# A two-layer vision tower on one core: slots of 64 rows, norms tile by tile, residuals on TensorE, experts in pairs

### What does this kernel compute?

```python
h = concat([cls_tok, patches(x) @ tok_W.T + tok_b])                 # [32, 17, 64]
h = h + lambda_attn(layernorm(h))    # softmax over tokens of k; lam = sm^T v; batch norm of lam; q @ bn
h = h + slice_attn(layernorm(h))     # 8 heads: softmax onto 64 slices, attention among slices, back, W_out
h = h + causal_attn(layernorm(h))    # relu(q k^T) masked, divided by row counts, @ v @ Wo
h = h + moe(layernorm(h))            # 16 experts, hidden 128, every expert on every token, top 2 weighted:
                                     # (silu(x @ w1[e]) * (x @ w2[e])) @ w3[e] * dispatch[:, e]
```

### What was edited?

Tiles keep six images, but lie in two slots of 64 rows with three images (51 rows) each, so that per-image products become 64x64 quadrants. The norm is taken tile by tile, by one instruction with two scalars a tile, reads the residual sum from PSUM, and its mean and variance in the third norm are taken in the slice pipeline. The residual sums of both attentions are made by TensorE (a product with the identity into the accumulating bank). In the slice attention the maximum is subtracted by TensorE, and the masking of the token products goes to GpSimd. The operands of the token products aren't split into parts. Down products come for two experts on two column halves, their results are weighted and summed by VectorE and GpSimd, and a closing product adds the two halves. The core of the diff:

```diff
@@ embedding (TensorE) @@
-                    mm_(bank[2][0:D, :], tokwT[:, k - 1, :], pixT[:, (k - 1) % 2, :], k == 1, k == NCH).then_inc(s["tok_ps"], 1)
+                    for t in range(NT):
+                        for a in range(halves[t]):
+                            last = mm_(bank[3][slot_rows(a), t * D:(t + 1) * D], half_tile(pixT[:, (k - 1) % 2, :], t, a), tokwT[:, k - 1, :],
+                                       False, k == NCH and t == NT - 1 - a)
+                    last.then_inc(s["tok_ps"], 1)
@@ norms and residuals @@
-                nc.vector.tensor_tensor(xc[:, :, :], h[:, :, :], lmv[:, :, 0:1].to_broadcast([R, NT, D]),
-                                        ALU.subtract).then_inc(s["ln_cen"], 1)
-                nc.vector.tensor_tensor(xn[:, :, :], xc[:, :, :], rstd[:, :].unsqueeze(2).to_broadcast([R, NT, D]),
-                                        ALU.mult).then_inc(s["ln_xn"], 1)
+                for t in range(lo, hi):
+                    nc.vector.tensor_scalar(xn[:, t, 0:kept], src[:, t, 0:kept], lmv[:, t, 0:1], rstd[:, t:t + 1],
+                                            ALU.subtract, ALU.mult).then_inc(s["ln_xn"], 1)
-            def residual(k, ps):
-                nc.vector.tensor_tensor(h[:, :, :], h[:, :, :], ps[...], ALU.add).then_inc(s["h_upd"], 1)
+            def tokens_kept(layer):
+                mm_(bank[RESIDUAL_BANK[layer]][:, 0:NT * D], ident[:, :], h[:, :, :].rearrange("p t d -> p (t d)"), True, False)
@@ slice attention @@
-                    nc.vector.tensor_tensor(lg[:, u % 2], ps, umax[:, t, p, :].unsqueeze(2).to_broadcast([128, H, S]),
-                                            ALU.subtract).then_inc(s["u_sub"], 1)
+            def attention_shift(t, p):
+                    for q in range(2):
+                        last = shift_(bank[5 + q][:, 0:HH * S].rearrange("p (k g) -> p k g", k=HH),
+                                      umax[:, t, p, q::2].unsqueeze(2).to_broadcast([128, HH, S]))
-                for hd in range(H):
-                    last = mm_(bank[7][0:rt, hd * S:(hd + 1) * S], mm[0:rt, t % 2, hd, 0:rt], sn[0:rt, t % 2, hd, :])
+                for hd in range(H):
+                    for a in range(halves[t]):
+                        last = mm_(bank[7][slot_rows(a), hd * S:(hd + 1) * S], mm[slot_rows(a), t % 2, hd, :], sn[slot_rows(a), t % 2, hd, :])
-                    mm_(bank[3 + n % 4][:, 0:HALF], gramh[:, hd, :], xS[:, cols], True, False)
-                    mm_(bank[3 + n % 4][:, 0:HALF], graml[:, hd, :], xS[:, cols], False, True).then_inc(s["t1_ps"], 1)
+                    mm_(bank[1 + n % 3][:, 0:HALF], gram[half, k // 2, :, :].rearrange("p q d -> p (q d)"),
+                        xF[half, i * HALF:(i + 1) * HALF]).then_inc(s["t1_ps"], 1)
+            def own_image(t):                       # GpSimd; ScalarE has copied mm from PSUM
+                nc.gpsimd.tensor_tensor(mm[0:q, t % 2, :, 0:w], mm[0:q, t % 2, :, 0:w],
+                                        same[0:q, 0:w].unsqueeze(1).to_broadcast([q, H, w]), ALU.mult).then_inc(s["m_sb"], 1)
@@ experts (TensorE) @@
-                mm_(bank[4 + n % 2][:, 0:HALF], pick[:, e:e + 1].to_broadcast([LOW + E, HID]), dispT[:, columns(n)]).then_inc(s["db_ps"], 1)
+                mm_(bank[spread_bank(d)][:, 0:HALF], sel[:, 2 * j:2 * j + 2, :].rearrange("p e d -> p (e d)"),
+                    dispT[:, i * HALF:(i + 1) * HALF]).then_inc(s["db_ps"], 1)
-                mm_(bank[6 + i][0:D, 0:HALF], w3[:, e, :], hidw[:, n % RING, :], e == 0, e == E - 1).then_inc(s["e_out"], 1)
+            def down(j):
+                for i in range(2):
+                    for c in range(2):
+                        last = mm_(bank[6 + i][c * D:(c + 1) * D, 0:HALF], w3[:, 2 * j + c, :], hid[:, (UNITS * j + 2 * c + i) % HIDS, :])
+                    last.then_inc(s["e_down"], 1)
+            def sums(v, start, stop):
+                for t in range(NT):
+                    for a in range(2):
+                        last = mm_(bank[t // (NT // 2)][slot_rows(a), ...], v[:, c0:c0 + SL], twin[:, :], ...)
@@ experts (VectorE, GpSimd) @@
-                nc.vector.tensor_tensor(hidw[:, n % RING, :], hid[:, n % RING, :], bank[4 + n % 2][:, 0:HALF], ALU.mult).then_inc(s["e_w"], 1)
+                nc.vector.tensor_tensor(share[:, d % SHARES, :], product[:, d % (2 * PRODUCTS), :], bank[spread_bank(d)][:, 0:HALF], ALU.mult).then_inc(s["e_w"], 1)
+                nc.gpsimd.tensor_tensor(mine, mine, share[:, d % SHARES, :], ALU.add).then_inc(s["e_acc"], 1)
```

More of the change, by code:

```diff
@@ L35, in vit_tower_kernel, with half_tile, members, spreads @@
     XC = HALF // N
-    FIRST = (512 // R) * R
+    FULL = 512 // P
+    FIRST = FULL * R
+    REST = 2 * (NT - FULL) - 1
     IH = 8
     NCH = C * PATCH // IH
-    assert D == 64 and S == 64 and B * HP == 128 and R <= 128 and HID == 128 and C == 3
+    assert D == SL and S == 64 and B * HP == P and HW <= SL and B == 2 * GH * (NT - 1) + 2 and HID == P and C == 3
     LOW = 32
[L43 to L47, removed]
+    NORM_FILL, SLICES_FILL, SOFTMAX_FILL = (1, 7, 0, 8), (6, 6, 6, 0), (8, 0, 0, 0, 8, 4)
+    NG = NT // 3
+    NORM_PARTS = [((0, n), (n, NT)) for n in (3, 3, NT - 1, 3)]
+    RESIDUAL_BANK = (2, 3)
+    halves = [1 if t == NT - 1 else 2 for t in range(NT)]
+    width = [2 * N if t == NT - 1 else HW for t in range(NT)]
+    pairs = [1 if t == NT - 1 else GH for t in range(NT)]
+    def half_tile(v, t, a):
+        return v[:, t * R + a * HW:t * R + a * HW + SL]
+    def members(t, p):
+        if t == NT - 1:
+            return ((0, 0, 0), (0, 1, 1))
+        return ((0, p, 0), (1, p, 1))
+    def spreads(t):
+        return width[t] // N
+    def slot_rows(a):
+        return slice(a * SL, (a + 1) * SL)
+    def own(ps, n):
+        return ps.rearrange("p (b s) -> p b s", s=SL)[:, 0:n, 0:HW]
     with ExitStack() as ctx:
@@ L66, in vit_tower_kernel @@
         tokw = region[0:D, XIN + PIX:XIN + PIX + C * PATCH * PATCH]
[L67 to L72, removed]
+        PAIRS, UNITS = E // 2, 4
+        SILUS, HIDS, PRODUCTS, SHARES, RING = 4, 8, 5, 4, 5
+        silu, hid, product = (region[:, o * HALF:(o + n) * HALF].rearrange("p (a n) -> p a n", a=n)
+                              for o, n in ((0, SILUS), (SILUS, HIDS), (SILUS + HIDS, 2 * PRODUCTS)))
+        assert (SILUS + HIDS + 2 * PRODUCTS) * HALF <= region.shape[1] and HID == 128
+        zx = region[:, 0:2 * GH * H * S].rearrange("p (a i n) -> p a i n", a=2, i=GH)
+        rowkind = sb("rowkind", [2, P])
+        rowbias = sb("rowbias", [2, D])
         wk_a = sb("wk_a", [A, D])
@@ L196, in vit_tower_kernel @@
             kexp = early.enter_context(nc.sbuf_tensor("kexp", [D, T], F32))
[L197 to L202, removed]
+            sm = early.enter_context(nc.sbuf_tensor("sm", [P, NT, D], F32))
+            vexp = early.enter_context(nc.sbuf_tensor("vexp", [P, NT, GH, D], F32))
+        fe = sb("fe", [128, 2, GH, H, S])
+        shares = fe[:, 0].rearrange("p i h g -> p (i h g)")
+        share = shares[:, 0:SHARES * HALF].rearrange("p (a n) -> p a n", a=SHARES)
+        assert SHARES * HALF + TP - T <= GH * H * S
+        gap = sb("gap", [128, 32])
         with ExitStack() as early:
@@ L413, in spread_z @@
                     act.wait_ge(s["l_ps"], sum(pairs[0:t - 1]))
-                for i in (2 * p, 2 * p + 1):
-                    nc.scalar.activation(zx[0:rows[t], t % 2, i, :], bank[7][0:rows[t], :], ACT.Copy,
-                                         scale=imgmask[0:rows[t], i:i + 1]).then_inc(s["z_sb"], 1)
+                q = halves[t] * SL
+                nc.scalar.activation(zx[0:q, t % 2, p, :], bank[7][0:q, :], ACT.Copy, scale=imgmask[0:q, p:p + 1]).then_inc(s["z_sb"], 1)
             def slices(t):
@@ new lines, in silu_step, with keep_product @@
+                nc.scalar.activation(silu[:, n % SILUS, :], bank[2 * n % RING][:, 0:HALF], ACT.Silu).then_inc(s["e_silu"], 1)
+            def keep_product(j, i):
+                act.wait_ge(s["e_down"], 2 * j + i + 1)
+                if j >= PRODUCTS:
+                    act.wait_ge(s["e_w"], 2 * (j - PRODUCTS) + i + 1)
+                evac(product[:, 2 * (j % PRODUCTS) + i, :], bank[6 + i][:, 0:HALF]).then_inc(s["e_y"], 1)
+            for j in range(PAIRS):
+                if j == GATED + 1:
+                    act.wait_ge(s["d_ps"], 1)
+                    act.wait_ge(s["d_zeros"], 1)
+                    for i in range(2):
+                        c0 = i * (NT // 2) * R
+                        n = T - c0 if i else NT // 2 * R
+                        evac(dispT[0:D, c0:c0 + n], bank[5][i * D:(i + 1) * D, 0:n]).then_inc(s["d_sb"], 1)
+                for u in range(UNITS):
+                    silu_step(UNITS * j + u)
+                    if j == 0 and u == 2:
+                        act.wait_ge(s["g_sub"], 1)
+                        nc.scalar.activation(gth[:, :], gr2[:, :], ACT.Tanh, scale=0.5).then_inc(s["g_exp"], 1)
```

(191 more changed lines are left out.)

1079 lines of the change are left out of this document (585 added, 494 removed).

### Where does the old version spend its time?

The page is one execution under the profiler, slowest core; times in us unless marked ns, Lnnn a source line. Parts: engine busy times, 40 slices in busy tenths (PEclk is TensorE's granted clock), DMA queues, the critical chain, the costliest instruction groups (busy, mean ns, idle before and its releaser), DMA issues.

```text
span 289.3 us, 4897 instructions
## 1 busy us (share of the span) xinstructions
PE 250.8 (87%) x1930; PEld 178.3 (62%) x1930; DVE 144.2 (50%) x358; ACT 103.3 (36%) x218; POOL 50.1 (17%) x91
## 2 busy tenths in 40 slices
PE   7598699776998989797779978877999999999993
PEld 6237429665887968686679757764554555455541
DVE  0624555788469889888442142573333333332321
ACT  2228420564656666666411146342111111111100
POOL 6810120010111523232126920000000000000000
PEclk9689777799689999999957997567555555555555
DMA  3410300000000000003920000000000000000000
GB/s 111 169 42 16 74 0 3 1 0 2 0 2 0 2 2 3 2 2 78 180 38 2 0 2 0 1 0 2 0 0 0 0 0 0 2 0 0 1 0 19
DMA packets 9886, 5.49 MB, mean 19 GB/s; under 512 B 5190, under 2 KB 9286, under 8 KB 9864
## 3 DMA queue, kind: packets, MB, share of 16 engines
q1 hardware_dynamic: 9864, 5.19, 8.4%
HBM read 5.04 MB, written 0.14 MB: 18 GB/s over the span
## 4 chain that ended last, share of the span: by engine, by line
PE 71%; DVE 17%; ACT 5%; issue 4%; POOL 2%; ACTq 0%; POOLq 0%; DVEq 0%
PE bank L937 66%; PE bank L940 5%; DVE t1l L763 2%; ACT etx L286 1%; DVE umax L817 1%; DVE lg L821 1%; DVE nsum L791 1%; DVE snT L797 1%; DVE lstats L636 1%; DVE usum L828 1%; ACT xT L286 1%; DVE dispT L617 1%; DVE mm L807 1%; DVE nsum L789 1%; DVE xn L647 1%
## 5 line engine op out<-in xcount | busy, mean ns | idle before, releaser
L506 ACT ACTIVATE region<-bank 128x272 f32<-128x272 f32 x32 | 12.6, 395 | 69.1 <-PE bank L937 69.1
L937 PE MATMUL bank<-region,w 128*64 128x272 f32 x64 | 37.2, 688 | 0.0
L937 PE MATMUL bank<-ident 128*128 128x128 f32 x184 | 30.7, 327 | 3.0 <-POOL ident L535 1.6
L918 DVE TENSOR_TENSOR region<-region,bank 128x272 f32<-128x272 f32 x32 | 14.0, 437 | 35.3 <-PE bank L937 35.3
L937 PEld LDWEIGHTS bank<-ident 128*128 128x128 f32 x184 | 27.6, 233 | 5.0 <-ACT vox L286 2.3
L937 PEld LDWEIGHTS bank<-dispT,pick 48*128 48x128 f32 x32 | 8.9, 279 | 26.7 <-issue 25.0
L875 DVE TENSOR_TENSOR region<-region,bank 128x272 f32<-128x272 f32 x32 | 14.0, 437 | 22.5 <-PE bank L937 21.4
L590 POOL TENSOR_TENSOR fe<-fe,urec 128x512 f32<-128x512 f32 x16 | 16.6, 1042 | 40.7 <-DVE urec L830 40.7
L937 PE MATMUL bank<-sn,region 102*64 102x64 f32 (+1 forms) x512 | 20.4, 238 | 3.1 <-issue 3.1
L937 PEld LDWEIGHTS bank<-sn,region 102*64 102x64 f32 (+1 forms) x512 | 18.1, 150 | 7.8 <-issue 5.7
L415 ACT ACTIVATE region<-bank,imgmask 102x512 f32<-102x512 f32 (+1 forms) x32 | 19.7, 684 | 1.9 <-PE bank L937 1.9
(11 more groups left out here) (234 smaller groups left out, 449.6 us busy)
## 6 DMA issues: line engine op xcount, KB each, us to landing
w<-in_L_ffn_w_dram SPq DMA_DIRECT2D x5, 512.0 KB, 7.6
region<-in_x_dram SPq DMA_DIRECT2D x12, 128.0 KB
region<-in_L_tok_W_dram SPq DMA_DIRECT2D x1, 192.0 KB, 3.1
wfx_a<-in_L_ffn_W_fx_dram SPq DMA_DIRECT2D x1, 128.0 KB
wx_a<-in_L_ffn_W_x_dram SPq DMA_DIRECT2D x1, 128.0 KB
wout<-in_L_ffn_W_out_dram SPq DMA_DIRECT2D x1, 128.0 KB, 2.5
out_dram<-xn SPq DMA_DIRECT2D x1, 127.5 KB
wv<-in_L_ffn_W_v_dram SPq DMA_DIRECT2D x2, 16.0 KB
```

Of the source, the lines that this page charges most:

```text
L506: nc.scalar.activation(silu[:, n % RING, :], bank[n % 2][:, 0:HALF], ACT.Silu).then_inc(s["e_silu"], 1)
L918: nc.vector.tensor_tensor(hidw[:, n % RING, :], hid[:, n % RING, :], bank[4 + n % 2][:, 0:HALF], ALU.mult).then_inc(s["e_w"], 1)
L937: return nc.tensor.matmul(o, l, r, start=start, stop=stop)
```

### How long did it take before?

| | |
|---|---|
| time, median of 3 (lowest, highest) | 300.98 us (291.0, 302.9) |
| profiled execution: its own time, its span | 291.0 us, 289.3 us |
| busy: TensorE, VectorE, ScalarE, GpSimd | 250.8, 144.2, 103.3, 50.1 us |
| mean granted TensorE clock | 0.752 |

### What did the forecast say?

The prediction took TensorE to bound the last third of the kernel, at a clock of 0.50. Savings of 24 + 19 + 9 + 6 + 5 = 63 us from 301 gave 238 us, 80% between 215 and 260.

### Faster or slower?

The edit saved 31.9% of the run time.

The kernel after takes 197.29 us (median of 12, 194.91 to 197.93) and the kernel before, on the same chips, 291.1 us (median of 12, 288.0 to 303.96). The ratio is 0.681, 95% interval 0.678 to 0.684: 94 us less by the medians.

The account below looks back on a forecast made before the run.

Parts of the forecast that it names:

- the 2.82 us of an old unit: Expert stage: one expert on half of the tokens starts every 2.82 us, with the clock at 0.50.
- a gain of 24 us was forecast: Expert stage: broadcasts for two experts at once, paired downs and ups during the gate wait give back about 24 us.
- the 1.10 to 1.50 us put down for two: Expert stage: two downs on different column halves overlap, 1.10 to 1.50 us a pair, 17.6 to 24 instead of 35.2.
- slice logits that follow each other every 38 ns with a mean of 233 each: Slice stage: 480 records alternating between column halves take 18.4 us, read as showing that such halves overlap.
- The 0.52 and 1.20 us: Expert stage: parts of an old unit's time, 0.52 for the broadcast of the share, 1.20 for four up products.
- That VectorE and ScalarE don't bound the stage: New expert stage: VectorE and ScalarE have some 21 and 19 us of work and don't bound it.
- forecast 22 with its operands and the third norm's moments: Slice stage: 15 us from five tiles at 11 instead of 14.0, 4 from unsplit operands, 3 from moments inside the pipeline.
- The first attention: forecast 5: First attention: its folds move into waits, saving 5 us.
- forecast 6 and 6: Embedding: no transposed copy, starts before the constants, 6 us; four norms: no residual addition, wait for one tile, 6 us.
- All that is outside the experts was forecast at 39 us: Savings outside the expert stage: 19 slice stage with operands, 9 norms with moments, 6 embedding, 5 first attention.
- The strongest way to the other side: Column halves run in sequence, small matmuls cost the slice stage issue time, low clock spreads: 305 us; slower 0.02.

### Why was the prediction wrong in its size?

The forecast was 238 us with a range of 215 to 260; 197.3 us lies below it. The direction and most of the mechanisms held. The step that failed is the clock of the expert stage.

**The main cause of the outcome is TensorE's granted clock in the expert stage.** The prediction took the 2.82 us of an old unit, measured at 0.50 (1.2 GHz), and scaled every product from it, as if the clock belonged to the stage. In the new kernel it is 1.00 (2.4 GHz) all through the stage. The gain of 94 us splits into three measured steps. From the kernel before to a hybrid with all new stages ahead and the old expert stage with 48-row broadcasts: 291.1 to 259.3 us, 32 us. The hybrid with broadcasts over 128 rows and nothing else changed: 218.5 us, 41 us, by the clock and the shorter unit (a chain of 212 matmul records went from 86.7 to 45.5 us). The clock is most of that: in the old kernel with filling products ahead of the stage, the same chain with 48 rows took 49.7 us at 1.00, so some 37 us are the clock and 4 the shorter unit. The new expert form in place of the old one at an equal clock: 197.3 us, 21 us.

**What held the clock low.** The old kernel came into the stage after 10.4 us in which TensorE was busy for 6.9 at a mean clock of 0.67; 2 us into the stage the clock fell to 0.50 and stayed there for 82 us, although a matmul was in flight in all of them. Two changes free it, each alone in the old kernel: thirty filling products ahead of the stage (the clock came back behind the first ten and stayed; ratio to before 0.880), or the 32 broadcasts over 128 rows instead of 48, with zeros in the added rows (the clock came back 3 us into the stage; 259.7 us, ratio 0.896). With the old order and its 48 rows put back into the new kernel, it stayed at 0.50 for 86.6 us. So the stream with 48-row products held a high clock after a dense entry but didn't bring it back after a thin one, and the stream with 128 rows did. Whether it is the rows in use or the pauses around such a product that decide, no run tells apart. The Trainium skill, TensorE: Matmul & The Clock Gate (What's actually happening), says that the low clock is the default and that activity releases it; the traces agree for the filling products, but in the old stage the clock stayed at 0.50 while the profile has TensorE busy in 82.2 of 82.2 us. The new kernel differs at both points: its broadcasts have 128 rows, and it has up products to do during the gate, so that the clock doesn't fall there (1.00 from 152 to 187 us). Which of the two it needs wasn't tried in its own form; with the old order of expert work and 128 rows in its place, the clock fell for only 3 us.

**The form of the expert stage: a gain of 24 us was forecast, 21 measured, at the other clock.** The counts were right: 32 units of ups, 16 broadcasts, downs in twos. The overlap of column halves is whole, at the lower end of the 1.10 to 1.50 us put down for two: in the old kernel, with the downs alone put in twos on different halves, two took 1.11 us where one took 1.10, and the kernel 275.2 us (ratio 0.940). The Trainium skill, TensorEngine Tiling (Array Packing), Key Properties, says that tiles load weights and multiply in parallel; the trace agrees (two in 1.11 us). The sign that the prediction read this from, slice logits that follow each other every 38 ns with a mean of 233 each, doesn't prove it: the old kernel's 184 records of identity products on all 128 columns also take 167 ns each with a mean of 327. The 0.52 and 1.20 us that it took for a broadcast and four ups held the price of the 48 rows, 0.47 us a unit at the low clock (2.83 us with 48 rows, 2.36 with 128), which the new form doesn't pay. At the high clock four old units take 5.7 us (4 x 1.42) and a new pair 3.55, 17 us in eight pairs; the remaining 4 are put down to the work that moved into the wait for the gate, which no run shows alone. That VectorE and ScalarE don't bound the stage was right: TensorE is busy in 26.7 of its last 28.0 us.

**The slice stage: 14.0 us a tile to 11, forecast 22 with its operands and the third norm's moments; measured 27.** A tile takes 11.2 and 9.9 us. The stage with its norm went from 117.3 to 90.6 us. No run takes its changes apart.

**The first attention: forecast 5, measured 1.** The foldings did move, but the stage's 278 matmul records (153 before) keep TensorE busy for 26.1 us instead of 24.5, at a mean clock of 0.71 instead of 0.76, with 0.50 from 25 to 40 us. What share the added small products and the filling products have in that, and what the clock, isn't shown.

**Embedding and norms: forecast 6 and 6; measured 4.7 for the embedding with the first norm and 3.3 for the causal attention with the fourth.** Sized somewhat high. All that is outside the experts was forecast at 39 us and came to 32 to 36.

The strongest way to the other side, that the halves run one after another and the low clock spreads, happened in neither part.

### What carries over to other kernels?

When a stage runs at a granted clock of 0.50 although TensorE is never idle, ask first what would bring the clock back, and price a rewrite of the stage at both clocks: here the clock was worth some 37 us and the rewrite 21. Look for products that use few rows inside a stream of full ones, and pad them with zeros to 128; that alone took 10% off the old kernel. Fill the wait ahead of a long stage with its own work, as the new kernel does with its ups before the gate, or with products without use, which alone took 12% off the old kernel.

### What did the runs show of the hardware that was not expected?

- The granted clock depended on what came before: the same stream of units ran at 0.50 for 82 us after a thin entry and at 1.00 for 49.6 us after a dense one.
- A product over 48 rows between products over 128 costs 0.52 us to its successor and delays the next step to 0.40, where 128 rows take 0.22 and 0.23 (272 columns, clock 0.50). The Trainium skill, TensorEngine Tiling (Array Packing), Key Properties, says that a change of tiling mode drains TensorE; these rows fit that if a product over 48 rows counts as such a change, which no run here shows.
- Four down products on two column halves took 1.07 and 1.08 us in the two orders, column by column or token half by token half (197.3 and 197.9 us for the kernel), where one alone takes 0.60 us at that clock and two on the same half took 1.06 us (over 65 rows). So the products needn't be issued in turns to overlap.
- With its 32 broadcasts over 128 rows the old kernel gained 39.7 us in its expert stage and lost 9.9 us ahead of it, where the granted clock was 0.80 instead of 0.93 from 95 to 165 us; a like loss stands in the traces of two other variants of that kernel. What brings that lower clock about stays open.
- The new kernel has a new wait: GpSimd splits the expert weights (4.50 and 4.48 us) and only then fills the masks and ranks, and VectorE waits 3.5 us for the last of these fills before it masks the causal attention at 145.88 us; TensorE then waits 0.8 us for the result. Another order wasn't tried.
